# Last batch of the expert attention: sums of exponentials spread by a TensorE product, output products by group in two banks

## What was changed

For batch 15 alone, the way through DRAM is left out. `through_memory(b)` is false for it, and with it go the eight gathering DMAs, the reciprocal of 128 x 64, the store and the four reads of `scratch_e`, POOL's four products and the old output products. In their place, at four points named in `LAST_SUMS` (one for each group):

- PE multiplies `o_e` of the group with a new constant 0/1 matrix `sel_sum`, one matmul of 128x128 by 256 columns for each choice, into bank 4 or 5. Every row of a head then holds this head's sum.
- DVE takes the reciprocal of that bank, 128 x 512, and multiplies it with `o_e` of the group. The result `last_on` lies in the memory of `v_l`.

In slot 7 of period 16 PE then does the output products: `bo` into bank 6 for the first half of the tokens and into bank 7 for the second, and for each group four `wo` products, two for each bank, behind that group's `last_on_ready`. `sel_sum` is one more load of 128 x 256 in fp32 at the end of the constants' loads; the semaphore `values_ready` is replaced by a count of `pool1_ready`. In the diff the first three changed guards are those of SP (slot 2; slots 5 and 7 likewise), POOL and DVE's `follow_ups`, then come DVE's `evacuations` and the end of its slot, and PE's `jobs`.

```diff
+            def through_memory(b):
+                return 0 <= b < B - 1
+            LAST_SUMS = ((B - 1, 16), (B - 1, 20), (B, 0), (B, 3))
+            last_steps = E.steps * B
...
-                    if i == 2 and valid(r - 1):
+                    if i == 2 and through_memory(r - 1):
-                    if i in (9, 10, 11, 12) and valid(b):
+                    if i in (9, 10, 11, 12) and through_memory(b):
-                    if i == 4 and valid(b):
+                    if i == 4 and through_memory(b):
...
-                        v.tensor_tensor(y_sum[:, t, :], x0[:, 0:D], x5[:, b % 4, t, :], ALU.add).then_inc(E.out_used, 1)
+                        of_batch = x0 if through_memory(b) else (x0, x1)[t]
+                        v.tensor_tensor(y_sum[:, t, :], of_batch[:, 0:D], x5[:, b % 4, t, :], ALU.add).then_inc(E.out_used, 1)
...
+                    if (r, i) in LAST_SUMS:
+                        g = LAST_SUMS.index((r, i))
+                        v.wait_ge(E.max_ps, last_steps + g + 1)
+                        v.reciprocal(last_on[:, :, g], max_bank(g % 2).rearrange("p (c s) -> p c s", c=CHOICES))\
+                         .then_inc(E.max_used, 1)
+                        v.wait_ge(E.max_used, last_steps + g + 1)
+                        v.tensor_tensor(last_on[:, :, g], o_e[:, :, g], last_on[:, :, g], ALU.mult).then_inc(last_on_ready, 1)
...
-                    if i in (2, 6) and valid(b):
+                    if i in (2, 6) and through_memory(b):
+                    if (r, i) in LAST_SUMS:
+                        g = LAST_SUMS.index((r, i))
+                        take(4 + g % 2, E.max_used, last_steps + g + 1)
+                        pe.wait_ge(E.o_ready, G * (B - 1) + g + 1)
+                        for c in range(CHOICES):
+                            last = mm(max_bank(g % 2)[:, c * S:(c + 1) * S], sel_sum[:, c, :], o_e[:, c, g, :])
+                        last.then_inc(E.max_ps, 1)
+                    if (r, i) == (B, 7):
+                        for t in range(T):
+                            take(6 + t, E.out_used, T * (B - 1) + t + 1)
+                            mm((x0, x1)[t][:, 0:D], routeT[:, (B - 1) % 4, t * P:(t + 1) * P], bo[:], stop=False)
+                        for g in range(G):
+                            pe.wait_ge(last_on_ready, g + 1)
+                            for t in range(T):
+                                for c in range(CHOICES):
+                                    last = mm((x0, x1)[t][:, 0:D], last_on[:, c, g, t * P:(t + 1) * P], wo[:, c, g, :], start=False,
+                                              stop=c == CHOICES - 1 and g == G - 1)
+                                if g == G - 1:
+                                    last.then_inc(E.out_ps, 1)
```

More of the change, by code:

```diff
@@ L261, in program @@
         sel_mask = sb("sel_mask", [P, CHOICES, P])
+        sel_sum = sb("sel_sum", [P, CHOICES, P])
         ps = ctx.enter_context(nc.psum_tensor("ps", [P, 8, 512], F32))
@@ L273, in program @@
         pool1_ready = sem("pool1_ready")
-        values_ready = sem("values_ready")
+        last_on_ready = sem("last_on_ready")
         y_stored = [sem(f"y_stored{p}") for p in range(2)]
@@ L285, in program @@
             (router_w[:], a["router_w"]), (router_b[:], a["router_b"].partition_broadcast(P)),
-            (sel_pick[:], a["sel_pick"]), (sel_weight[:], a["sel_weight"]), (sel_mask[:], a["sel_mask"]),
+            (sel_pick[:], a["sel_pick"]), (sel_weight[:], a["sel_weight"]), (sel_mask[:], a["sel_mask"]), (sel_sum[:], a["sel_sum"]),
         ]
@@ L313, in program @@
         tri = sb("tri", [P, E1, E1])
+        last_on = v_l[:].rearrange("p n t h s -> p (n t h s)")[:, 0:CHOICES * G * S].rearrange("p (c g s) -> p c g s", c=CHOICES, g=G)
         x0, x1 = ps[:, 6, :], ps[:, 7, :]
@@ L1107, in slot @@
                         rows_of_sums(b, E)
-                    if i == 5 and valid(r - 1):
+                    if i == 5 and through_memory(r - 1):
                         b = r - 1
@@ L1123, in slot @@
                         rows_of_sums(r + 2, L)
-                    if i == 7 and valid(r - 1):
+                    if i == 7 and through_memory(r - 1):
                         b = r - 1
@@ L1233, in slot @@
                             pool.wait_ge(ex.stored[n], DMA * PAIR * UNITS)
-                        pool.memset(v_e[:], 1.0).then_inc(values_ready, 1)
+                        pool.memset(v_e[:], 1.0).then_inc(pool1_ready, 1)
                     if i == 0:
@@ L1355, in slot @@
                     if (r, i) == (FIRST_SCORES + 1, 0):
-                        act.wait_ge(values_ready, 1)
+                        act.wait_ge(pool1_ready, 5)
                     exponentials(r, i)
@@ L1992 @@
     sel_mask = np.zeros((P, CHOICES, J, ROW), np.float32)
+    sel_sum = np.zeros((J, ROW, CHOICES, J, ROW), np.float32)
     for choice in range(CHOICES):
+        for j in range(J):
+            sel_sum[j, 3 * HD * choice, choice, j] = 1.0
         for k in range(C):
@@ L2046 @@
         "sel_pick": sel_pick.reshape(P, CHOICES, P), "sel_weight": sel_weight.reshape(ROUTE, CHOICES, P),
-        "sel_mask": sel_mask.reshape(P, CHOICES, P),
+        "sel_mask": sel_mask.reshape(P, CHOICES, P), "sel_sum": sel_sum.reshape(P, CHOICES, P),
     }
```

## The program it belongs to

```python
def _L1_ffn_ref(x, router_w, router_b, wq, bq, wk, bk, wv, bv, wo, bo):
    probs = softmax(x @ router_w + router_b)          # 4 experts
    _, top2 = top_k(probs, 2)
    for e in range(4):
        member = (top2 == e).any(-1)                  # tokens that chose e
        ...                                           # its tokens in front: xg, validg, wg
        q, k, v = xg @ wq[e] + bq[e], xg @ wk[e] + bk[e], xg @ wv[e] + bv[e]   # 16 heads of 8
        att = softmax(where(validg, einsum('bqhd,bkhd->bhqk', q, k) * 0.5, -1e9))
        y = einsum('bhqk,bkhd->bqhd', att, v) @ wo[e] + bo[e]
        out = out.at[bidx, order].add(wg[..., None] * y)
    return out
# x = layernorm(x + _L1_ffn_ref(x, ...))
```

## Where the time went without the edit

| | |
|---|---|
| three timed runs, us | 1462.34, 1467.17, 1467.27 (median 1467.17) |
| the profiled execution's own time, us | 1468.78 |
| its span, first to last instruction, us | 1467.0 |
| granted TensorE clock, mean over the span | 0.887 |
| PE busy, share of the span | 1202.9 us, 82% |
| DVE busy | 946.5 us, 65% |
| ACT busy | 732.3 us, 50% |
| POOL busy | 670.1 us, 46% |
| DMA engines, mean | 60 GB/s |

### Profiler output for the unedited kernel

How to read it: one execution, slowest core, us unless ns; L and a number is a source line. 1 busy time by engine, 2 the same in 40 slices (tenths; PEclk the granted TensorE clock), 3 DMA queues, 4 the chain that set the end, 5 groups by cost and what they waited for, 6 DMA issues and landing times.

```text
span 1467.0 us, 30546 instructions
## 1 busy us (share of the span) xinstructions
PE 1202.9 (82%) x11648; PEld 727.4 (50%) x11648; DVE 946.5 (65%) x2273; ACT 732.3 (50%) x1244; POOL 670.1 (46%) x1058
## 2 busy tenths in 40 slices
PE   5877785767658889899998889989999888898982
PEld 2554674655224345455554545455555555455552
DVE  4788341445368877777777767777677767755620
ACT  3654332234333566565666656666566565563440
POOL 3367333743467245364453635446354342433412
PEclk7998798788575889999999999999999999998986
DMA  9800465642110001101011010201101011011011
GB/s 340 336 23 33 137 197 160 183 144 76 27 27 23 10 2 40 32 14 40 7 44 32 14 36 10 44 15 32 34 12 44 3 43 32 14 44 32 6 36 38
DMA packets 69928, 88.50 MB, mean 60 GB/s; under 512 B 22510, under 2 KB 54424, under 8 KB 66200
## 3 DMA queue, kind: packets, MB, share of 16 engines
q1 hardware_dynamic: 65688, 78.16, 18.7%
q0 software_dynamic: 4096, 8.40, 2.0%
HBM read 53.08 MB, written 32.24 MB: 58 GB/s over the span
## 4 chain that ended last, share of the span: by engine, by line
PE 42%; DVE 26%; POOL 7%; SPq 7%; ACT 7%; issue 6%; DMA 4%; DVEq 0%; ACTq 0%; POOLq 0%
PE ps L1644 19%; DVE mneg_e L1467 8%; PE ps L1722 7%; PE ps L837 4%; PE ps L1745 3%; PE ps L933 3%; SPq L1101 3%; DVE mneg_l L1467 3%; POOL gathered L541 2%; SPq L1097 2%; PE ps L946 2%; DMA sums_l<-o_l 1%; SPq L1119 1%; POOL q_low L1184 1%; PE ps L1841 1%
## 5 line engine op out<-in xcount | busy, mean ns | idle before, releaser
L1310 ACT ACTIVATE probs<-ps 128x1024 f32<-128x1024 f32 x384 | 389.8, 1024 | 245.3 <-PE ps L1644 243.5
L1467 DVE TENSOR_REDUCE mneg_e<-ps 128x2 f32<-128x512 f32 x512 | 336.9, 685 | 60.7 <-PE ps L1644 58.0
L1644 PE MATMUL ps<-k_high,q_high 32*128 32x256 f16 x1024 | 163.7, 284 | 49.0 <-DVE mneg_e L1467 37.9
L1467 DVE TENSOR_REDUCE mneg_l<-ps 128x2 f32<-128x512 f32 x256 | 167.4, 682 | 46.9 <-PE ps L1644 45.6
L1644 PE MATMUL ps<-q_high,k_high 32*128 32x256 f16 x1024 | 141.8, 277 | 3.6 <-ACT probs L1310 3.5
L1722 PE MATMUL ps<-probs,v_e 128*32 128x256 f32 x2048 | 138.2, 388 | 6.8 <-ACT v_e L1335 4.7
L1644 PE MATMUL ps<-q_low,k_high 32*128 32x256 f16 x1024 | 140.9, 274 | 0.0
L1644 PE MATMUL ps<-q_high,k_low 32*128 32x256 f16 x1024 | 139.8, 272 | 0.0
L1263 POOL TENSOR_TENSOR on_e<-o_e,on_e 128x512 f32<-128x512 f32 x64 | 80.7, 1274 | 65.9 <-DMA on_e<-scratch_e 65.9
L1644 PE MATMUL ps<-kT,qT 32*128 32x256 f16 x512 | 74.7, 281 | 34.0 <-DVE mneg_e L1467 17.0
L1644 PEld LDWEIGHTS ps<-k_high,q_high 32*128 32x128 f16 x1024 | 54.4, 93 | 94.3 <-DVE mneg_e L1467 61.3
(11 more groups left out here) (239 smaller groups left out, 2494.9 us busy)
## 6 DMA issues: line engine op xcount, KB each, us to landing
by_expert<-expert_w SPq DMA_DIRECT2D x12, 1536.0 KB, 14.3
on_e<-scratch_e SPq DMA_DIRECT2D x64, 256.0 KB, 4.9
expert_w<-in_expert_w SPq DMA_DIRECT2D x48, 321.0 KB, 3.5
tokens<-by_expert SPq DMA_DIRECT2D x48, 128.0 KB, 2.6
by_expert<-y_tokens SPq DMA_DIRECT2D x48, 128.0 KB, 1.9
on_l<-scratch_l SPq DMA_DIRECT2D x128, 32.0 KB, 1.9
sums_l<-o_l SPq DMA_DIRECT2D x128, 2.0 KB
q_high<-shiftT_e SPq DMA_DIRECT2D x128, 2.0 KB
```

Of the source, the lines that this page charges most:

```text
L1310: act.activation(probs[:, probs_slot(r, i)].rearrange("p j s -> p (j s)"), s_banks(i).rearrange("p j s -> p (j s)"), ACT.Exp, scale=0.5 if ...
L1467: v.tensor_reduce(to, tiles(max_bank(k)), axis=AX, op=ALU.max, negate=True).then_inc(kind.max_used, 1)
L1644: return pe.matmul(o, l, r, start=start, stop=stop)
```

## Timing with the edit

Run time went down by 0.78%.

| | before | after |
|---|---|---|
| median of 11 runs each, us | 1467.27 | 1459.51 |
| lowest and highest | 1462.34, 1491.8 | 1452.58, 1465.61 |
| ratio after / before, 95% interval | | 0.9922 (0.9895 to 0.9949) |
| span of the profiled execution, us | 1467.0 | 1463.8 |

The changed kernel is 0.78% faster, within 0.51% to 1.05%. The medians alone differ by 7.8 us, 0.53%, and the means by 11.5, of which 2.1 come from one run of 1491.8 us of the kernel before. The forecast was 1457.0 us, with a range of 1452 to 1462; the median lies 2.5 us above the forecast and inside the range.

The account below looks back on a forecast made before the run. The prediction took the 20.3 us row of hops after batch 15's last `o_e` as the bound; 1468.78 us less 10.2 gave 1458.6, lowered to 1457.0 for the runs' median, range 1452 to 1462.

Parts of the forecast that it names:

- The DRAM round and POOL's products go, on the path: Batch 15, between the last `o_e` and the first output product: 20.3 us of DMAs, waits and POOL products disappear.
- Reciprocal 3.28 us: DVE's 128 x 512 reciprocal in each group of batch 15: 3.28 us, extrapolated from three smaller reciprocals.
- The bound from above, 4.38: Rival for DVE's reciprocal: 64-column time times eight, 4.38 us each, gain only 5.8, total 1461.4 us; chance 0.10.
- the ordinary pass, 0.68: Rival for DVE's reciprocal: 0.68 us like other passes, PE then the bound, gain 14.6, total 1452.5 us; chance 0.07.
- A loop of 6.74 us a turn: PE and DVE per group: sum, reciprocal, product, `o_e`, half a `weigh` and handovers total 6.74 us against 5.46 before.
- The clock is full: PE in the new tail: assumed, with some doubt, to keep its full clock through the short pauses.
- the half clock on the output products only, 4 us: Rival for batch 15's output products: PE's clock falls, 4 us more, total 1461 us; chance 0.15.
- All output products wait for bank 6: End of batch 15: no output product starts before batch 14's second `y_sum` frees bank 6, at 1440.8 or 1440.9.
- The second bank saves 0.4 us: Batch 15's output products: two banks save only the wait for the read between the halves, some 0.4 us.
- Output products 4.9 us: PE at the end of batch 15: all 18 matmuls in one piece at the full clock, 4.9 us.
- Sum of the tail: 10.2 us: Whole tail of batch 15: the last read done at 1446.2 against 1456.39, a gain of 10.2 us.
- The slower side: Rival for the reciprocals before `o_e`: gain gone at 5.8 us each, over 0.5% slower from 7.7; chance 0.03.

Follow-up runs that it names:

- banks 0 and 1: The changed kernel with batch 15's output products in banks 0 and 1 instead of 6 and 7: tail 31.7 us; one run only, 1466.06 us.
- the earlier sums alone: The changed kernel with the sums of groups 0 to 2 one slot earlier: tail 29.6 us, ratio 0.9872 to the kernel before.

## Looking back

### Why the prediction was right, point by point

- *The DRAM round and POOL's products go, on the path.* Right: no DMA and no POOL product is left in the chain after.
- *Reciprocal 3.28 us.* It measured 3.36. The line through the three small reciprocals held to eight times the largest of them, to within 0.08 us, and that with a bank as the source, which those did not have. The bound from above, 4.38, and the ordinary pass, 0.68, are both out. Of the Trainium skill, VectorE: DVE Perf Modes, section "First, the fixed hardware budget": its repeat count of 8, read as eight cycles a column, gave the prediction's estimate of 4.3 us, and the measured 6.3 ns a column do not agree.
- *A loop of 6.74 us a turn.* In the second profile of the changed kernel a turn at the full clock was 6.9 (sums at 1407.02 and 1413.93 in its chain). A sum is 1.07 and not 0.87, for the row counts from the end of the piece in front: in the timeline those two products start at 1366.34, 0.16 us before that end, and last 1.03, while a sum starts 0.07 before the end of its `weigh` and lasts 1.13. Why it lasts 0.1 longer stays open.
- *The clock is full.* This step failed, and it is most of what was missed. The second `weigh` took 1.75 and the sum behind it 2.02, 1.7 us above the full clock, and in the second profile of this kernel 1.6. The prediction had named a granted clock of 0.5 after 1430 as a sign of being wrong, and it came: 0.50 in 1446 to 1448, where it cost nothing; the 1.7 us were lost just ahead of that mark and across it, from 1427.40 to 1431.17. The prediction had priced the half clock on the output products only, 4 us. There it did not fall in the two profiles of this kernel, but did with the earlier sums alone (3.2 us). A chain with PE in it should carry a part of such a price in its sum, not only as a rival: this loop gave 1.7 us.
- *All output products wait for bank 6.* Right, shown by banks 0 and 1.
- *The second bank saves 0.4 us.* Mis-sized: 1.7 us. The prediction had the wait on batch 14's normalisation as a cover of 1.1 us for the new kernel, but did not ask what it does to the old order, where it stands between the halves.
- *Output products 4.9 us.* 4.49 for the 36 records.
- *Sum of the tail: 10.2 us.* 8.3. The two turns took 7.59 and 7.85 us for 6.74 (2.0 too many, 1.7 of them the clock); from the third sum on it agrees within 0.1, in part by luck: the two sums left were some 0.2 each too cheap, the two reciprocals 0.1 each, and the output products 0.4 too dear.
- *The slower side.* The price was checked: with the reciprocal doubled to 6.7 us the kernel is slower than before by 0.51% (0.16% to 0.87%). The prediction had the point of balance at 5.8 us each and 7.7 for 0.5%; the doubled one reached 0.5% already at 6.7, for the half clock came on top.

### What to carry to other kernels

A round through DRAM at the very end of a program, where nothing else runs, was paid in full here (20.3 us), and replacing it is worth what the new chain leaves over: price the new chain with the iterated operation at its own rate per column, and see in whose queue it stands in front of what. Work that is to be done group by group needs its output place free as early as its first input; look up who frees the bank before counting on the overlap. And where runs of one program scatter more than an edit brings, compare the stretch that the edit touches, from one marked instruction to another.

### What the runs showed of the hardware

- A DVE reciprocal costs a constant time per column on a small fixed part: 178, 352, 549 and 3358 ns for 4, 32, 64 and 512 columns, the last read from PSUM.
- PE's half clock came after quite short pauses too. With the earlier sums PE was busy until about 1445.9, paused 2.0 us, and ran the next products at 0.50 (7.71 us). In the second profile of the changed kernel the same products ran at the full clock (4.49 us) after a pause of 2.0 us too. In the first profile of the changed kernel the clock fell to 0.50 in the middle of the second `weigh`, behind pauses of 0.84 and 0.31 us.
- The opening of the same tail came 20 us apart in profiles whose work up to there is the same but for the place of the first sum (1405.95 to 1426.27), 14.5 us apart in the two of the changed kernel, while its tail was 32.7 us both times.
